# Expert attention with ten score tiles for a head and a pair of experts instead of twelve

## The chip, the core and the metric

One core of one Trainium2 chip runs the whole program in one launch. The metric is the device time of an execution in microseconds (us). TensorE is called PE (its weight loads PEld), VectorE DVE, ScalarE ACT, GpSimd POOL, SyncE SP.

## What is computed

A tower of five layers on 16 images of 1024 tokens with 64 features: a patch embedding, a linear attention, a routed feed-forward layer, a softmax attention, and last the expert attention, the only one that the change touches. Its reference, cut (b images, n = 4 heads, e = 4 experts a head, s = 1024 tokens, d = 16):

```python
sx = einsum('bsh,ndh->bnsd', x, hl_w) + hl_b
q = einsum('bnsd,neod->bneso', sx, wq)          # each expert its own queries
k = einsum('bnsd,nod->bnso', sx, wk); v = einsum('bnsd,nod->bnso', sx, wv)
scores = einsum('bnesd,bntd->bnest', q, k) * d ** 0.5 + causal
qkv = einsum('bnest,bntd->bnesd', softmax(scores), v)
qkv = where(sx == 0, 0.0, qkv)
# then: softmax gate over experts, mix + residual, layernorm, two fc layers,
# layernorm, softmax gate over heads; h = h + result
```

## The kernel before

The 64 heads (16 images x 4) run through one software pipeline. The scores of a head are made twice. In the *query* orientation (queries on the partitions, `query_tile`, L1707) DVE takes from each row its maximum (`maximum`, L2040); the maxima are turned by PE ("m" jobs), copied by ACT and written by SP into a row of the q operand, so that in the *key* orientation (keys on the partitions, `key_tile`, L1730) the scores come out with the maximum already subtracted. ACT takes the exponential of these (`probabilities`, L1924), POOL zeroes the upper triangle of a diagonal block (`causal` on POOL, L2277), and PE multiplies with the values (`values`, L1746) into the bank `ps_o`. In the query orientation the causal mask is added by four bf16 matmuls (`causal` on PE, L1719). Query tiles belong to the next head (g + 1), key tiles to the present one.

A tile is 128 rows by up to 512 columns for two experts (two PSUM banks); j = 0, 1 is the pair of experts. Block row `qb` or `kb` (0 to 7) and column half `c` give a block; only blocks at or under the diagonal exist, and those on it are 128, 256, 384 or 512 columns wide. `KEY_STEPS` and `QUERY_STEPS` list twelve blocks each, so a head has NTILE = 24 periods p. In period p PE issues key tile p, query tile p of the next head, on even p the values of step p/2 - 2, and a small job if one stands there. Three slots (`ring`) take key and query tiles in turn: key tile p uses the slot of query tile p-2 and waits for maximum p-2 (`s1_max`); query tile p uses that of key tile p-1 and waits for exponential p-1 (`s2_exp`). `probs` has three buffers, one a step.

The order of everything else is written out by hand: `SLOT_ITEMS` and `EXTRA_ITEMS` place small jobs at (head of the image, period): "m" maxima to rows, "r" outputs to token rows, "v" values, "x" features of the next image, "q", "k", "s" its projections and seen flags, "fxT", "f1", "f2", "foT", "fg" the layers after the attention. They share the one bank `ps_m`, so a job waits until the one before has been read (`read`). `GATE_AT`, `MIXED_AT` and `OUT_AT` place DVE's steps of the gate and of the two norms, `mixed_at` and `out_at` POOL's. Each engine runs its list in order. SP issues for each head the DMAs of k, the seen flags (`live`) and q (`head_rows`), and the rows of maxima (`head_maxima`).

## Time and profile before

| what | us |
|---|---|
| median of 3 runs (lowest, highest) | 3664.28 (3653.73, 3679.14) |
| the profiled execution, its own time | 3671.64 |
| its span, first to last instruction | 3669.9 |
| expert attention, first to last exponential, within the span | 1337.3 to 3601.0 |

The profile follows one execution. "Busy" is the time in which at least one instruction of an engine runs. Matmuls are pipelined, so a busy PE is not a PE at its peak, and the start of a step to the start of the next tells more than its length. A wait is idle time of an engine ahead of an instruction, put down to what ended it. The loop's steady part is read in a stretch from 1480 to 3550 us, which leaves out the first four heads and the last.

### The profile page before, as it was taken

What the parts mean: (1) busy time and instruction counts of PE and PEld (TensorE: products, weight loads), DVE (VectorE), ACT (ScalarE), POOL (GpSimd) and SP (SyncE); (2) the same over time, 40 slices, a digit from 0 to 9 for tenths busy, and PEclk for the clock granted to TensorE, in tenths of its full rate; (3) what the DMA queues carried; (4) which work ended last, traced back from release to release, by engine and by line L of the source; (5) the groups of instructions that cost most, each with busy time, mean ns of one, the idle gap of its engine ahead of it and who ended that gap; (6) DMA issues with size and microseconds to landing.
All of it is one profiled execution on the core that took longest, in us unless ns stands there. A gap on an engine that the chain in (4) does not pass through costs nothing.

```text
span 3669.9 us, 64166 instructions
## 1 busy us (share of the span) xinstructions
...
## 2 busy tenths in 40 slices
...
DMA packets 64278, 132.13 MB, mean 36 GB/s; under 512 B 38233, under 2 KB 38361, under 8 KB 61913
## 3 DMA queue, kind: packets, MB, share of 16 engines
...
q14 instruction: 97, 0.79, 0.1%
...
## 4 chain that ended last, share of the span: by engine, by line
PE 39%; DVE 14%; ACT 7%; issue 4%; POOL 1%; SPq 0%; DMA 0%; POOLq 0%; DVEq 0%
PE exp_ps_o L1746 11%; PE exp_ring L1730 9%; DVE exp_neg_max L2040 8%; PE exp_ring L1707 7%; ACT exp_probs L1924 5%; PE exp_ps_m L1777 3%; PE exp_ring L1719 2%; DVE exp_oT L2065 1%; PE exp_ps_m L1833 1%; PE exp_ps_m L1761 1%; PE exp_ps_m L1799 1%; PE exp_ps_m L1794 1%; ACT exp_fT L1959 1%; PE exp_ps_m L1809 1%; DVE exp_q_lo L2077 1%
## 5 line engine op out<-in xcount | busy, mean ns | idle before, releaser
L2040 DVE TENSOR_REDUCE exp_neg_max<-exp_ring 128x2 f32<-128x1024 f32 (+3 forms) x1536 | 1448.0, 952 | 306.6 <-PE exp_ring L1719 196.6
L1924 ACT ACTIVATE exp_probs<-exp_ring 128x1024 f32<-128x1024 f32 (+3 forms) x1536 | 1225.0, 808 | 675.4 <-PE exp_ring L1730 667.9
L2277 POOL TENSOR_SCALAR_AFFINE_SELECT exp_probs<-exp_probs 128x256 f32<-128x256 f32 x1024 | 415.4, 406 | 1234.2 <-ACT exp_probs L1924 1229.1
L1730 PE MATMUL exp_ring<-exp_q,exp_k 64*128 64x512 f32 (+3 forms) x3072 | 719.0, 445 | 57.8 <-DVE exp_neg_max L2040 48.2
L1707 PE MATMUL exp_ring<-exp_k,exp_q 63*128 63x512 f32 (+3 forms) x3072 | 607.5, 381 | 98.7 <-ACT exp_probs L1924 72.4
L1746 PE MATMUL exp_ps_o<-exp_probs,exp_v 128*32 128x512 f32 (+3 forms) x6144 | 667.8, 507 | 3.7 <-POOL exp_probs L2277 3.0
L1730 PEld LDWEIGHTS exp_ring<-exp_q,exp_k 64*128 64x128 f32 x3072 | 306.5, 185 | 647.5 <-DVE exp_neg_max L2040 321.6
L1707 PEld LDWEIGHTS exp_ring<-exp_k,exp_q 63*128 63x128 f32 x3072 | 307.9, 190 | 201.7 <-ACT exp_probs L1924 126.3
L1719 PE MATMUL exp_ring<-exp_masks 64*128 64x128 bf16 x4096 | 309.7, 225 | 0.0
L1279 DVE TENSOR_REDUCE att_neg_max<-att_ps_s 128x1 f32<-128x1024 f32 x128 | 156.4, 1224 | 113.7 <-PE att_ps_s L1127 113.7
L1243 ACT ACTIVATE att_probs<-att_ps_s 128x1024 f32<-128x1024 f32 x128 | 131.1, 1024 | 183.7 <-PE att_ps_s L1127 183.7
L2320 POOL TENSOR_TENSOR exp_t_stat<-exp_t_stat,exp_t_half 128x8 f32<-128x8 f32 x128 | 209.1, 1640 | 2.0 <-DVE exp_t_stat L2139 2.0
L1746 PEld LDWEIGHTS exp_ps_o<-exp_probs,exp_v 128*32 128x32 f32 x6144 | 122.6, 108 | 139.4 <-issue 65.9
L1719 PEld LDWEIGHTS exp_ring<-exp_masks 64*128 64x128 bf16 x4096 | 126.9, 97 | 97.2 <-issue 55.7
L1777 PEld LDWEIGHTS exp_ps_m<-f,exp_oT 128*128 128x128 f32 x1024 | 127.0, 195 | 46.7 <-issue 46.7
L1777 PE MATMUL exp_ps_m<-f,exp_oT 128*128 128x84 f32 x1024 | 146.7, 287 | 0.9 <-DVE exp_oT L2065 0.9
L337 POOL TENSOR_TENSOR moe_stat<-moe_stat,neg_half 128x8 f32<-128x8 f32 x16 | 26.2, 1637 | 323.6 <-DVE moe_stat L330 323.6
L1155 PE MATMUL att_ps_o<-att_probs,att_xn 128*64 128x512 f32 x512 | 137.9, 617 | 0.1
L1016 DVE TENSOR_TENSOR moe_h2g<-moe_h,moe_ps_b 128x512 f32<-128x512 f32 x96 | 66.1, 688 | 100.4 <-PE moe_ps_b L809 90.0
L289 DVE COPY h<-tok_ps_h 128x512 f32<-128x512 f32 x16 | 11.1, 691 | 166.1 <-PE tok_ps_h L255 166.1
L242 PE MATMUL tok_ps_e<-tok_x,tok_wt 128*64 128x512 f32 x512 | 114.4, 603 | 0.7 <-ACT tok_wt L273 0.7
L2065 DVE TENSOR_TENSOR exp_oT<-exp_ps_o,exp_live 128x512 f32<-128x512 f32 x128 | 87.7, 685 | 32.2 <-PE exp_ps_o L1746 32.2
...
## 6 DMA issues: line engine op xcount, KB each, us to landing
...
exp_q<-exp_q_hi SPq DMA_DIRECT2D x512, 64.0 KB, 2.3
exp_k<-exp_k_hi SPq DMA_DIRECT2D x128, 128.0 KB, 2.4
exp_q<-exp_q_lo SPq DMA_DIRECT2D x256, 64.0 KB, 2.3
exp_k<-exp_k_lo SPq DMA_DIRECT2D x128, 64.0 KB, 2.4
exp_live<-exp_sees SPq DMA_DIRECT2D x256, 32.0 KB, 2.0
exp_q<-exp_m_rows SPq DMA_DIRECT2D x256, 4.0 KB
...
```

The lines of the kernel that those rows point to most:

```text
L1155: last = nc.tensor.matmul(ps_o[D * k:D * k + D, cols], xn2[q % V4][:, t, 0, :], probs[:, t % 4, cols], start=j == 0, stop=j == PAIRS - 1, ...
L1243: nc.scalar.activation(probs[:, t % 4, :], ps_s[:, 1, :], ACT.Exp).then_inc(s2_exp.sem, 1)
L1279: nc.vector.tensor_reduce(neg_max[:, t:t + 1], ps_s[:, slot, :], axis=AX_X, op=ALU.max, negate=True).then_inc(s1_max.sem, 1)
L1707: last = nc.tensor.matmul(slot[:, e, 0:w], q_in[n][j][64 * e:64 * e + 63, P * qb:P * qb + P], k_in[n][64 * e:64 * e + 63, 512 * c:512 * c ...
L1719: last = nc.tensor.matmul(slot[:, e, cols], masks[rows, 0, part, :], masks[rows, 1, part, :], start=False, stop=part == 1)
L1730: last = nc.tensor.matmul(slot[:, e, 0:w], k_in[n][64 * e:64 * e + 64, P * kb:P * kb + P], q_in[n][j][64 * e:64 * e + 64, q0:q0 + w], star ...
L1746: last = nc.tensor.matmul(ps_o[32 * e:32 * e + 32, q0 - 512 * c:512], v[:, kb, n, :], probs[:, step % 3, e, 0:w], start=kb == 0, stop=step ...
L1777: last = nc.tensor.matmul(ps_m[:, 84 * t:84 * t + 84], oT[:, c, P * t:P * t + P], tw.fw("gate", lo=84 * n, n=84), start=True, stop=True)
L1924: nc.scalar.activation(probs[:, step % 3, 2 * j:2 * j + 2, 0:w], ring[(2 * p) % 3][:, :, 0:w], ACT.Exp, scale=float(DH) ** 0.5).then_inc(s ...
L2040: nc.vector.tensor_reduce(neg_max[:, c, 2 * j:2 * j + 2, qb], ring[(2 * p + 1) % 3][:, :, 0:w], axis=AX_X, op=ALU.max, negate=True).then_i ...
L2277: nc.gpsimd.affine_select(block, block, pattern=[[0, 2], [1, P]], base=0, channel_multiplier=-1, compare_op=ALU.is_ge, fill=zero).then_inc ...
L2320: nc.gpsimd.tensor_tensor(t_stat[:, 1, 2, cols], t_stat[:, 1, 1, cols], t_half[:, cols], ALU.pow).then_inc(s["n_root"], 1)
```

## The change

Each table now lists tiles, of one or two blocks: ten key tiles and ten query tiles, so a head has 20 periods. Key blocks (0,1) and (0,3), and (1,5) and (1,7), lie side by side in a tile of 512 columns. Query blocks (0,0) and (4,1), 128 columns each, and (1,0) and (5,1), 256 each, share a tile. The maximum of a shared query tile is one reduction with two results for each expert, written through a wider buffer `all_max`; its causal masks are four matmuls whose moving operand is repeated for both blocks. Exponentials of a shared key tile are one instruction; POOL selects its two diagonal blocks one after the other; the values of a shared step are two groups of matmuls behind one wait. As 20 is no multiple of 3, slots and buffers of `probs` are now counted on over the heads.

All small jobs get new periods. The features of the next image move from head 1 to head 0, the turning and hidden layer of the mixed outputs ("fxT", "f1", "f2") from head 2 to heads 1 and 2, the output norm from heads 2 and 3 mostly into head 2, the seen flags from head 1 to head 2; the head gate takes two pieces instead of three. SP issues `live` after q, not before it.

```diff
-KEY_STEPS = [(0, 0), (0, 3), (0, 1), (0, 2), (1, 0), (1, 7), (1, 1), (1, 6), (1, 2), (1, 5), (1, 3), (1, 4)]
-QUERY_STEPS = [(3, 0), (0, 0), (7, 0), (1, 0), (4, 0), (2, 0), (5, 0), (4, 1), (6, 0), (5, 1), (7, 1), (6, 1)]
+KEY_TILES = [[(0, 0)], [(0, 1), (0, 3)], [(0, 2)], [(1, 0)], [(1, 6)], [(1, 1)], [(1, 5), (1, 7)], [(1, 2)], [(1, 3)],
+             [(1, 4)]]
+QUERY_TILES = [[(3, 0)], [(0, 0), (4, 1)], [(7, 0)], [(1, 0), (5, 1)], [(4, 0)], [(2, 0)], [(5, 0)], [(6, 0)], [(7, 1)],
+               [(6, 1)]]
...
-SLOT_ITEMS = {1: ("m", 1), 5: ("r", 1), 17: ("r", 0), 19: ("m", 0)}
-EXTRA_ITEMS = {(0, 0): ("v", 0), (0, 3): ("v", 1), (1, 3): ("x", 0), (1, 7): ("x", 1), (1, 9): ("q", 0),
-               (1, 11): ("q", 1), (1, 13): ("k", 0), (1, 15): ("k", 1), (1, 21): ("s", 0), (1, 23): ("s", 1),
-               (2, 3): ("fxT", 0), (2, 7): ("f1", 0), (2, 9): ("f1", 1), (2, 13): ("f2", 0), (2, 15): ("q", 2),
-               (2, 21): ("q", 3), (3, 18): ("foT", 0), (3, 20): ("fg", 0), (3, 21): ("fg", 1), (3, 22): ("fg", 2)}
-GATE_AT = (12, 13, 14, 15, 18, 19)
-MIXED_AT, OUT_AT = ((1, 0), (1, 1), (1, 4), (1, 5)), ((2, 17), (2, 18), (3, 0), (3, 1))
...
+SLOT_ITEMS = {1: ("m", 1), 5: ("r", 1), 11: ("r", 0), 15: ("m", 0)}
+EXTRA_ITEMS = {(0, 0): ("v", 0), (0, 3): ("v", 1), (0, 13): ("x", 0), (0, 17): ("x", 1), (0, 19): ("q", 0),
+               (1, 3): ("q", 1), (1, 9): ("k", 0), (1, 13): ("k", 1), (1, 17): ("fxT", 0), (1, 19): ("f1", 0),
+               (2, 3): ("f1", 1), (2, 7): ("f2", 0), (2, 9): ("s", 0), (2, 13): ("s", 1), (2, 17): ("q", 2),
+               (2, 19): ("q", 3), (3, 9): ("foT", 0), (3, 13): ("m", 0), (3, 15): ("fg", 0), (3, 17): ("fg", 1)}
+GATE_AT = (10, 11, 12, 13, 15, 16)
+MIXED_AT, OUT_AT = ((1, 0), (1, 1), (1, 4), (1, 5)), ((2, 9), (2, 10), (2, 13), (2, 14))
...
             def causal(slot, count, w):
...
+                        at = slot[:, e, 0:count * w].rearrange("p (b w) -> p b w", w=w)[:, :, w - P:w]
+                        mask = masks[rows, 1, part, :].unsqueeze(1).to_broadcast([64, count, P])
+                        last = nc.tensor.matmul(at, masks[rows, 0, part, :], mask, start=False, stop=part == 1)
...
             def key_tile(g, n, p):
+                j, slot = p % 2, ring[2 * (NTILE * g + p) % 3]
+                for c, kb, q0, w, at in key_parts(p // 2)[0]:
+                    for e in range(2):
+                        last = nc.tensor.matmul(slot[:, e, at:at + w], k_in[n][64 * e:64 * e + 64, P * kb:P * kb + P],
+                                                q_in[n][j][64 * e:64 * e + 64, q0:q0 + w], start=True, stop=True)
...
             def maximum(g, p):
+                    out = all_max[:, at:at + 2 * step].rearrange("p (b m) -> p b m", m=step)[:, :, 0:2 * NT]
+                    out = out.rearrange("p b (e t) -> p e b t", t=NT)[:, :, :, 0]
+                    scores = slot[:, :, 0:2 * w].rearrange("p e (b w) -> p e b w", w=w)
+                nc.vector.tensor_reduce(out, scores, axis=AX_X, op=ALU.max, negate=True).then_inc(s["s1_max"], 1)
...
-                            elif p == 22:
+                            elif p == 19:
                                 gate_mix(g - 1, (n - 1) % NH, b)
...
-FG_TILES = ((0, 1, 2), (3, 4, 5), (6, 7))
+FG_TILES = ((0, 1, 2, 3), (4, 5, 6, 7))
...
             def causal(g, p):
+                for part in key_parts(step)[0]:
+                    block = probs[:, (NSTEP * g + step) % 3, 2 * j:2 * j + 2, part[4]:part[4] + P]
+                    last = nc.gpsimd.affine_select(block, block, pattern=[[0, 2], [1, P]], base=0,
+                                                   channel_multiplier=-1, compare_op=ALU.is_ge, fill=zero)
+                last.then_inc(s["s2_mask"], 1)
```

## Rows read from the trace of the kernel before

**Rows 1.** The tile probs: exponentials, count, min/median/max ns, first and last start.
```profile
L1924 ACT ACTIVATE exp_probs<-exp_ring x1536: 362/910/1047, 1337.3 to 3601.0; 128x1024 f32<-128x1024 f32 x192
```
**Rows 2.** Busy time by stretch: us, busy (instructions) by engine, PE clock, DMA.
```profile
1480.00:3550.00 2070.00, 1930.56 (x17443) 969.65 (x17442) 1716.88 (x2529) 1325.00 (x1910) 954.43 (x1579) 0.98 0.22 40
```
**Rows 3.** Waits from 1480 to 3550 us: who <- for whom: total us, times, longest.
```profile
PEld exp_ring L1730 <- DVE exp_neg_max L2040: 301.3, 447, 1.7
DVE exp_neg_max L2040 <- PE exp_ring L1719: 165.4, 317, 1.3
PEld exp_ring L1707 <- ACT exp_probs L1924: 114.6, 282, 1.0
DVE exp_neg_max L2040 <- PE exp_ring L1707: 91.7, 173, 1.8
ACT exp_fg L1970 <- DVE exp_fg L2158: 15.5, 14, 1.1
```
**Rows 4.** Groups by shape, 1200 to 3660 us: maxima; busy us, mean ns, idle before.
```profile
L2040 DVE TENSOR_REDUCE exp_neg_max<-exp_ring 128x2 f32<-128x1024 f32 x768 | 930.0, 1219 | 209.3 <-PE exp_ring L1719 106.9 <-PE exp_ring L1707 99.6 <-issue 0.2
...
L2040 DVE TENSOR_REDUCE exp_neg_max<-exp_ring 128x2 f32<-128x512 f32 x256 | 175.6, 691 | 82.2 <-PE exp_ring L1719 80.9
L2040 DVE TENSOR_REDUCE exp_neg_max<-exp_ring 128x2 f32<-128x256 f32 x256 | 106.7, 417 | 6.4 <-PE exp_ring L1719 4.2
```
**Rows 5.** The same view: exponentials.
```profile
L1924 ACT ACTIVATE exp_probs<-exp_ring 128x1024 f32<-128x1024 f32 x768 | 778.6, 1021 | 357.3 <-PE exp_ring L1730 352.2
L1924 ACT ACTIVATE exp_probs<-exp_ring 128x768 f32<-128x768 f32 x256 | 207.2, 811 | 85.8 <-PE exp_ring L1730 83.6
...
L1924 ACT ACTIVATE exp_probs<-exp_ring 128x256 f32<-128x256 f32 x256 | 96.7, 378 | 128.2 <-PE exp_ring L1730 128.1
```
**Rows 6.** PE in order of time: start us, length, line, operation, shapes.
```profile
2439.32 1.06 PE L1746 MATMUL exp_ps_o<-exp_probs,exp_v 128*32 128x512 f32 x8
2440.32 0.50 PE L1730 MATMUL exp_ring<-exp_q,exp_k 64*128 64x512 f32 x2
2440.66 0.40 PE L1707 MATMUL exp_ring<-exp_k,exp_q 63*128 63x512 f32 x2
...
2443.32 0.33 PE L1730 MATMUL exp_ring<-exp_q,exp_k 64*128 64x128 f32 x2
2443.49 0.28 PE L1707 MATMUL exp_ring<-exp_k,exp_q 63*128 63x128 f32 x2
2443.61 0.29 PE L1719 MATMUL exp_ring<-exp_masks 64*128 64x128 bf16 x4
2443.70 0.42 PE L1730 MATMUL exp_ring<-exp_q,exp_k 64*128 64x384 f32 x2
...
2447.76 0.42 PE L1746 MATMUL exp_ps_o<-exp_probs,exp_v 128*32 128x128 f32 x8
2448.12 0.39 PE L1730 MATMUL exp_ring<-exp_q,exp_k 64*128 64x256 f32 x2
```
**Rows 7.** Groups by shape: query tiles of 384 and 128 columns.
```profile
L1707 PE MATMUL exp_ring<-exp_k,exp_q 63*128 63x384 f32 x512 | 106.2, 387 | 27.8 <-ACT exp_probs L1924 27.6 <-DVE exp_neg_max L2040 0.2
...
L1707 PE MATMUL exp_ring<-exp_k,exp_q 63*128 63x128 f32 x512 | 74.1, 286 | 18.7 <-ACT exp_probs L1924 16.5 <-DVE exp_neg_max L2040 0.4
```
**Rows 8.** Groups by shape: POOL's selects.
```profile
L2277 POOL TENSOR_SCALAR_AFFINE_SELECT exp_probs<-exp_probs 128x256 f32<-128x256 f32 x1024 | 415.4, 406 | 1234.2 <-ACT exp_probs L1924 1229.1
```
**Rows 9.** Groups by shape: two of DVE's small jobs.
```profile
L2123 DVE TENSOR_REDUCE exp_mix<-exp_weighed 128x128 f32<-128x512 f32 x64 | 65.2, 1018 | 1.6 <-POOL exp_weighed L2297 1.6
L2077 DVE SCALAR_TENSOR_TENSOR exp_q_lo<-exp_ps_m,exp_wb,exp_q_hi 128x512 fp32r<-128x512 f32 x62 | 46.2, 745 | 22.5 <-ACT exp_q_hi L1937 20.5
```
**Rows 10.** All engines in order of time, at the stage's start; idle before in brackets.
```profile
1297.87 2.48 SPq L1648 DMA_DIRECT2D exp_live<-exp_sees  x4
...
1310.18 0.80 PE L1707 MATMUL exp_ring<-exp_k,exp_q 63*128 63x512 f32 x2 [14.16 <-DMA exp_q<-exp_q_hi]
```
**Rows 11.** SP's waits from 1480 to 3550 us, columns as in group 3.
```profile
SPq L1664 <- ACT exp_m_rows L1943: 1161.1, 116, 15.1
```

167 lines of the change are left out of this document (88 added, 79 removed).

## The prediction

> **What bounds the kernel now.** I read the stages first. The loop over 64 heads of expert attention runs from the first exponential at 1337.3 us to the last at 3601.0 us [rows 1]: 2263.7 us, 35.37 us a head, 62% of the span. In its steady part, 1480 to 3550 us, PE is busy 1930.6 of 2070.0 us, DVE 1716.9, ACT 1325.0, POOL 954.4, at a granted clock of 0.98 of full speed, the upper level [rows 2]. PE's 93% is not a full engine, since matmuls overlap in it; DVE's 83% leaves 353 us idle, which is 6.0 us in each of the 58.5 heads of the stretch (2070 / 35.37).
>
> Then the waits. DVE's maxima wait 165.4 + 91.7 us for query tiles of PE, while PE's weight loads wait 301.3 us for those maxima and 114.6 us for exponentials [rows 3]. (A load's wait also covers time in which matmuls before it still run, so these are upper ends.) The reader is to see a loop that closes on itself: three ring slots, key tile p may start only when maximum p-2 has freed its slot, query tile p only when exponential p-1 has. No engine is full; each loses time when the other's period is the longer one. So the time of a head is the instructions of PE or DVE plus what the 24 uneven periods waste.
>
> **The change, part by part.**
>
> *DVE.* Narrow query blocks share a tile: blocks of 2x128 and of 2x256 columns. Per head two pairs of maxima of 256 elements (417 ns each) become two of 512 (691), and two pairs of 512 become two of 1024 (1219) [rows 4]: 2 x (834-691) + 2 x (1382-1219) = 612 ns. The elements stay, four instructions' fixed part goes, about 150 ns each. Over 64 heads: 39 us.
>
> *ACT.* Four pairs of exponentials of 768 and 256 elements (811 + 378 ns) become four of 1024 (1021) [rows 5]: 4 x 168 = 0.67 us a head. ACT has slack (64% busy), so I count it at nothing by itself; the work that hides it is PE's and DVE's.
>
> *PE.* Its own steps, from start to next start [rows 6]: values of 512 columns 1.00 us (2439.32 to 2440.32), of 128 0.36 (2447.76 to 2448.12), so of 384 about 0.79 by interpolation; key tiles 0.34 (512) and 0.17 (128), so 0.28 (384). A merged step streams the same columns and pays the fixed part once. Values: 2 steps x (0.79+0.36-1.00) = 0.30. Keys: 4 x (0.28+0.17-0.34) = 0.44. Queries: a 128-wide tile takes 0.12 and its four mask matmuls 0.09 up to the next tile (2443.49, 2443.61, 2443.70). Merged, the eight mask matmuls of two tiles become four of double width; what that saves is not shown by a row. Its bounds are nothing and a whole tile's 0.21; I take half, 0.1, for each of 4 tiles: 0.4. Together 1.1 us a head, bounds 0.7 to 1.6.
>
> *Waits.* Query tiles of 384 and 128 columns stand beside the 128-wide key tiles (0,3) and (1,7) in the old order: their key tile is over before the exponential ahead has ended. PE waits 27.6 + 16.5 us for ACT there [rows 7], 0.69 us a head; those key tiles vanish. Bounds 0 and 0.69, since the same widths stand at one more step each and some of the wait moves on to the neighbours; I take 0.3.
>
> *POOL.* The 16 selects of a head stay (406 ns each, [rows 8]); a merged tile has two, so its values can be released 0.41 us later. Values come two steps behind, over 3 us, and POOL is 46% busy: counted at nothing. Without that cover it would be 4 x 0.41 = 1.6 us a head.
>
> *Small jobs.* PE's feature, projection, hidden-layer, head-gate and transpose jobs, with their ACT copies, DVE rests and POOL norms, move earlier or closer; each keeps its instructions, except that the head gate is issued in two pieces, not three. Three places matter. (a) End of a head: the reduction of the gate mix (1018 ns) and, in two heads of four, a rest of q (745 ns) [rows 9] now stand between the last maximum and the next head's first, with the late maxima. Before, a maximum stood between them. Queued behind them on DVE is maximum 0, and for that waits key tile 2. The exposed part lies between 0 and 1.02 + 0.37 = 1.4 us; DVE's idle 6.0 us a head takes up most, I take 0.2. (b) The transpose of maxima ("m",0) of head 3 stands one period behind the copy that it needs, not seven; the sum before the output norm waits behind a select and a gate product on POOL. Each is once an image; 0 to about 1.5 us an image, I take 0.1 a head. (c) ACT waits 15.5 us for the head gate's subtraction in 14 images [rows 3], now asked for a period later: 0 to 0.28 us a head back, I take 0.1.
>
> *SP.* The four live DMAs go behind the twelve of q. At the stage's start PE sits idle 14.16 us for q, with 2.48 us of live issues in front of it [rows 10]: 2.5 us once. In the loop, SP waits 1161.1 us for maxima rows [rows 11], so its issues are hidden. New is that in head 2 SP waits for the seen flags of tile 13, and behind that stand head 3's maxima rows, asked for at tile 15. The live issues take 2.5 us, two periods some 3.4, so they are over by then; and from tile 15 the rows have five periods to the next head, as they had from tile 19 of 24. Exposed, the live issues would cost at most 2.5 us in each of 16 images.
>
> Sum: -1.1 (PE) - 0.3 (waits) + 0.2 (a) + 0.1 (b) - 0.1 (c) = -1.2 us a head; x 64 = -77, and -3 at the start (2.5, and 0.6 of DVE in the tiles ahead of the loop): -80. The profiled execution took 3671.6 us (span 3669.9 and 1.7 around it): 3592. The median of the runs shown is 7.4 lower, so 3584.
>
> DVE's 0.6 is not added: PE's and DVE's savings fall in the same periods. A second way to the number: if DVE's idle time keeps its share of a period, 6.0 x 20/24 = 5.0, a head takes 29.35 - 0.61 + 5.0 = 33.7, that is -1.6; if it stays 6.0, -0.6. My 1.2 lies between.
>
> **The rivals.**
>
> *Slots held longer (slower).* A merged tile occupies its slot for one long instruction where two short ones would have freed it in turns. For the query tiles the hold grows by 274 and 528 ns, two of each a head, 1.60 us; for the key tiles by 210 ns over the 768-wide one, four a head, 0.84 [rows 4, 5]. All of it exposed is +2.44 - 1.1 = +1.3 us a head; it decides from 45% exposed. At three quarters: +0.7 x 64 = 45, 3709. For it: PE's loads wait for exactly these instructions [rows 3]. Against: the 1219 ns form is the commonest already (768 of 1536 maxima), and a slot that is held longer is also asked for less often. The Trainium skill states such a rule (Perfetto Trace Analysis, Optimizing Scalar/DVE Operations): where these engines aren't saturated but cause bubbles on others, breaking instructions up may let work finish sooner. By it this change goes the wrong way and the rival's 3709 is its time; with DVE 83% busy the trace so far leaves it open. The same section puts the per-instruction cost of DVE on PSUM at about 125 ns; by that DVE would save 0.5 us a head, 32 us, where the rows say 39.
>
> *Hidden (same).* PE's savings land in periods where PE waits for DVE anyway, and (a) eats half of DVE's 0.6: -0.3 x 64 - 3 = -22, 3642. For it: 301.3 us of waits for DVE. Against: DVE itself idles 257 us for PE's query tiles, so shorter PE steps must reach it.
>
> *Idle falls with the periods (larger gain).* -1.6 x 64 - 3 = -105, 3559; with the whole 0.69 of rows 7, some 3530.
>
> **How the numbers follow.** Forecast, 3540 to 3625: 0.55. Larger gain, below 3540: 0.15. Hidden, 3628 to 3690: 0.20. Slots held longer, above 3700: 0.10. One per cent of 3664 (37 us) is about what a measurement of this kernel can tell from no change: faster 0.70, same 0.20, slower 0.10. The range 3520 to 3655 leaves out some 0.05 below and 0.15 above, and its ends come from the bounds: 1.6 of PE and the whole 0.69 of waits are -2.3 a head, 3664 - 150, a little outside; PE's 0.7 less 0.4 for (a), twice what I take, and 0.15 for (b), with no wait given back, is -0.15 a head, 3655.
>
> **What would show it.** 20 maxima and 20 exponentials a head, of 1280 each in all; groups of 512 and 1024 elements at 691 and 1219 ns (a slower reduction over two blocks would break the DVE term); 3072 mask matmuls, 1024 of them over 256 columns; key and value steps of 0.34 and 1.00 us for merged tiles; a head of about 34.2 us; DVE's waits for query tiles no larger; the wait for ACT at query tiles lower. The forecast fails if PE's waits for maxima at the start of a head grow by more than 1 us, or if merged steps take as long as the two that they replace.

## The result and the profile after

The changed kernel takes 3504.07 us (median of 4 runs, 3493.81 to 3509.15), the kernel before 3659.01 us beside it: ratio 0.9575, 95% interval 0.9545 to 0.9605. That is 155 us less where 80 were forecast, and below the range of 3520 to 3655. Its profiled execution took 3501.54 us.

The loop is shorter by as much. (The two profiled executions lie 170 us apart; the other 15 us come ahead of the loop, and the experiments say why.) The tile of the exponentials, columns as in [rows 1]:

```profile
L1947 ACT ACTIVATE exp_probs<-exp_ring x1280: 570/1024/1082, 1322.0 to 3430.5; 128x1024 f32<-128x1024 f32 x147, 128x512 f32<-128x512 f32 x36
```

From 1322.0 to 3430.5 us the loop lasts 2108.5 us, 32.95 us a head, against 2263.7 us and 35.37: 2.43 us a head, 155 us. The exponentials are 1280 instead of 1536. The steady stretch, columns as in [rows 2]:

```profile
1480.00:3390.00 1910.00, 1792.77 (x16367) 931.37 (x16363) 1673.62 (x2270) 1288.65 (x1662) 943.17 (x1564) 0.99 0.23 43
```

In 58.0 heads (1910 / 32.95) DVE is busy 28.9 us a head, about 0.5 less than before, and idle 4.1, not 6.0. Four of the waits that answer to [rows 3], from 1480 to 3390 us:

```profile
PEld exp_ring L1754 <- DVE exp_all_max L2073: 260.2, 368, 1.6
...
DVE exp_all_max L2073 <- PE exp_ring L1746: 123.4, 264, 1.5
...
PEld exp_ring L1731 <- ACT exp_probs L1947: 57.2, 108, 0.8
DVE exp_all_max L2073 <- PE exp_ring L1731: 51.3, 119, 0.7
```

DVE's waits for query tiles fell from 257 to 175 us, those of PE's weight loads at query tiles for exponentials from 114.6 to 57.2 us. Maxima and exponentials by shape, columns as in [rows 4]:

```profile
L1947 ACT ACTIVATE exp_probs<-exp_ring 128x1024 f32<-128x1024 f32 x1024 | 1042.5, 1023 | 413.2 <-PE exp_ring L1754 410.9
...
L2073 DVE TENSOR_REDUCE exp_all_max<-exp_ring 128x2 f32<-128x1024 f32 x768 | 927.3, 1215 | 122.0 <-PE exp_ring L1746 62.2 <-PE exp_ring L1731 57.0
...
L2073 DVE TENSOR_REDUCE exp_all_max<-exp_ring 128x2 f32<-128x768 f32 x256 | 243.7, 952 | 43.0 <-PE exp_ring L1746 37.0
...
L2073 DVE TENSOR_REDUCE exp_all_max<-exp_ring 128x4 f32<-128x1024 f32 x128 | 156.3, 1222 | 38.0 <-PE exp_ring L1746 37.5
...
L1947 ACT ACTIVATE exp_probs<-exp_ring 128x512 f32<-128x512 f32 x256 | 152.2, 595 | 145.7 <-PE exp_ring L1754 145.7
...
L2073 DVE TENSOR_REDUCE exp_all_max<-exp_ring 128x4 f32<-128x512 f32 x128 | 88.4, 691 | 13.2 <-PE exp_ring L1746 13.2
```

A reduction with four results takes as long as one with two over as many elements (1222 and 1215 ns, 691 as before), so DVE's instructions are as forecast. PE in order of time (start us, length, line; L1754 keys, L1731 queries, L1746 masks, L1769 values, L1792 a small job), with a maximum and a step of the shared kind:

```profile
2182.02 0.50 PE L1754 MATMUL exp_ring<-exp_q,exp_k 64*128 64x512 f32 x2
2182.36 0.40 PE L1731 MATMUL exp_ring<-exp_k,exp_q 63*128 63x512 f32 x2
...
2182.82 0.40 PE L1792 MATMUL exp_ps_m<-exp_ident_r,exp_m_cols 128*4 128x128 f32 x4
...
2183.15 0.50 PE L1754 MATMUL exp_ring<-exp_q,exp_k 64*128 64x384 f32 x4
...
2183.64 0.44 PE L1731 MATMUL exp_ring<-exp_k,exp_q 63*128 63x128 f32 x4
2183.92 0.39 PE L1746 MATMUL exp_ring<-exp_masks 64*128 64x256 bf16 x4
...
2184.24 1.06 PE L1769 MATMUL exp_ps_o<-exp_probs,exp_v 128*32 128x512 f32 x8
2184.36 0.69 DVE L2073 TENSOR_REDUCE exp_all_max<-exp_ring 128x4 f32<-128x512 f32 x1 [0.20 <-PE exp_ring L1746]
...
2185.24 0.50 PE L1754 MATMUL exp_ring<-exp_q,exp_k 64*128 64x384 f32 x4
...
2185.58 0.38 PE L1731 MATMUL exp_ring<-exp_k,exp_q 63*128 63x128 f32 x4
...
2190.84 1.07 PE L1769 MATMUL exp_ps_o<-exp_probs,exp_v 128*32 128x384 f32 x16
...
2191.85 0.49 PE L1754 MATMUL exp_ring<-exp_q,exp_k 64*128 64x512 f32 x2
```

A shared key tile takes 0.34 us (2185.24 to 2185.58) and a shared value step 1.01 (2190.84 to 2191.85), as forecast. The rows also show what the prediction did not look for. In the odd period that begins at 2182.02 PE issues keys, queries, masks and a small job, and the next period begins 1.13 us later, within a maximum of 1.21 us. In the even period at 2183.15 the values come on top, and the next begins 2.09 us later, far beyond the maximum of 0.69 us there: PE's own work sets it. (Weight loads wait 0.19 us for an exponential and 0.21 us for POOL within it.)

At the stage's start the wait for q is 11.47 us instead of 14.16 [rows 10], with the issues of live moved behind q:

```profile
1293.94 2.80 SPq L1682 DMA_DIRECT2D exp_live<-exp_sees  x4
...
1295.92 0.80 PE L1731 MATMUL exp_ring<-exp_k,exp_q 63*128 63x512 f32 x2 [11.47 <-DMA exp_q<-exp_q_hi]
```

### The profile page after: what moved, and what is told of

Read it like the earlier page. It is cut to its first block, busy times and chain, and to the rows that moved or that the text cites. A ratio compares the mean times of both kernels' runs of the same rounds, so it can differ in the third digit from the quotient of the medians.

```text
span 3499.7 us, 61478 instructions
## 1 busy us (share of the span) xinstructions
PE 3071.6 (88%) x24258; PEld 1635.1 (47%) x24258; DVE 2505.4 (72%) x3640; ACT 1913.4 (55%) x2502; POOL 1269.3 (36%) x1904
## 4 chain that ended last, share of the span: by engine, by line
PE 40%; DVE 14%; ACT 6%; issue 3%; POOL 1%; SPq 0%; DMA 0%; POOLq 0%; DVEq 0%
PE exp_ps_o L1769 12%; PE exp_ring L1754 10%; DVE exp_all_max L2073 8%; PE exp_ring L1731 6%; ACT exp_probs L1947 4%; PE exp_ps_m L1800 3%; PE exp_ring L1746 3%; PE exp_ps_m L1784 1%; PE exp_ps_m L1822 1%; DVE exp_mix L2155 1%; PE exp_ps_m L1856 1%; PE exp_ps_m L1817 1%; DVE exp_lg L2141 1%; PE exp_ps_m L1832 1%; PE exp_ps_m L1792 1%
## 5 line engine op out<-in xcount | busy, mean ns | idle before, releaser
L2073 DVE TENSOR_REDUCE exp_all_max<-exp_ring 128x2 f32<-128x1024 f32 (+3 forms) x1280 | 1411.0, 1111 | 216.3 <-PE exp_ring L1746 150.0
L1947 ACT ACTIVATE exp_probs<-exp_ring 128x1024 f32<-128x1024 f32 (+1 forms) x1280 | 1187.8, 937 | 558.9 <-PE exp_ring L1754 556.6
L1754 PE MATMUL exp_ring<-exp_q,exp_k 64*128 64x512 f32 (+3 forms) x3072 | 645.8, 427 | 79.9 <-DVE exp_all_max L2073 74.9
L1769 PE MATMUL exp_ps_o<-exp_probs,exp_v 128*32 128x512 f32 (+3 forms) x6144 | 640.9, 506 | 0.9 <-POOL exp_probs L2310 0.6
L1731 PE MATMUL exp_ring<-exp_k,exp_q 63*128 63x512 f32 (+3 forms) x3072 | 547.3, 372 | 61.6 <-ACT exp_probs L1947 43.1
L1754 PEld LDWEIGHTS exp_ring<-exp_q,exp_k 64*128 64x128 f32 x3072 | 280.9, 185 | 581.1 <-DVE exp_all_max L2073 281.2
L1731 PEld LDWEIGHTS exp_ring<-exp_k,exp_q 63*128 63x128 f32 x3072 | 290.9, 190 | 127.7 <-ACT exp_probs L1947 67.4
L1746 PE MATMUL exp_ring<-exp_masks 64*128 64x128 bf16 (+1 forms) x3072 | 261.6, 244 | 0.0
L1769 PEld LDWEIGHTS exp_ps_o<-exp_probs,exp_v 128*32 128x32 f32 x6144 | 136.5, 110 | 176.8 <-issue 142.1
L1746 PEld LDWEIGHTS exp_ring<-exp_masks 64*128 64x128 bf16 x3072 | 96.2, 97 | 113.8 <-issue 93.6
L693 POOL TENSOR_TENSOR lin_stat<-lin_stat,lin_half 128x16 f32<-128x16 f32 x8 | 23.2, 2909 | 244.7 <-DVE lin_stat L591 244.7
```

Of the source, the lines that this page charges most:

```text
L1731: last = nc.tensor.matmul(slot[:, e, w * i:w * i + w], q_in[n][j][64 * e:64 * e + 63, P * qb:P * qb + P], k_in[n][64 * e:64 * e + 63, 512 ...
L1746: last = nc.tensor.matmul(at, masks[rows, 0, part, :], mask, start=False, stop=part == 1)
L1754: last = nc.tensor.matmul(slot[:, e, at:at + w], k_in[n][64 * e:64 * e + 64, P * kb:P * kb + P], q_in[n][j][64 * e:64 * e + 64, q0:q0 + w] ...
L1769: last = nc.tensor.matmul(ps_o[32 * e:32 * e + 32, q0 - 512 * c:512], v[:, kb, n, :], probs[:, (NSTEP * g + step) % 3, e, at:at + w], star ...
L1947: nc.scalar.activation(probs[:, (NSTEP * g + step) % 3, 2 * j:2 * j + 2, 0:w], ring[2 * (NTILE * g + p) % 3][:, :, 0:w], ACT.Exp, scale=fl ...
L2073: nc.vector.tensor_reduce(out, scores, axis=AX_X, op=ALU.max, negate=True).then_inc(s["s1_max"], 1)
```

## The experiments

The stages ahead of the loop hold the same instructions in all these kernels and still bring its first exponential to between 1320.0 and 1346.7 us, so single times differ by up to 27 us for no reason in the loop. (The ratio is to runs of the kernel before on the same chip.) Next to the time, the loop of the profiled execution is therefore compared, and in it the mean length of heads 0, 1, 2 and 3 of an image: from a head's first exponential to the next one's, over 13 images, worked out from the starts in the trace. In a head without a stretch at the lower clock these lengths repeat within 0.08 us from image to image; head 3 of the kernel before is the exception and takes either 34.47 or 35.36 us, for a reason given below. The last column is the time in the loop in which the granted clock was 0.5, the 1.2 GHz level; the first 11 to 15 us of the loop, at this level in every kernel, are left out of it.

| kernel | tiles | time, us | ratio to before, 95% | loop, us | heads 0, 1, 2, 3, us | low clock, us |
|---|---|---|---|---|---|---|
| before | 12 | 3664.28 | 1 | 2263.7 | 35.32, 35.65, 36.51, 35.61 | 75 |
| after | 10 | 3504.07 | 0.9575 (0.9545 to 0.9605) | 2108.5 | 32.93, 33.27, 35.39, 31.51 | 48 |
| ten_old_places | 10 | 3667.62 | 1.0019 (0.9994 to 1.0043) | 2272.9 | 39.60, 35.56, 35.37, 33.13 | 164 |
| twelve_new_places | 12 | 3608.40 | 0.9853 (0.9818 to 0.9889) | 2206.0 | 34.94, 35.49, 34.67, 34.07 | 27 |
| r0_even | 10 | 3494.07 | 0.9546 (0.9518 to 0.9573) | 2103.1 | 33.50, 33.39, 33.86, 31.66 | 0 |
| mix_18 | 10 | 3486.41 | 0.9516 (0.9474 to 0.9558) | 2080.3 | 32.92, 32.87, 34.44, 30.87 | 17 |
| head3_odd | 12 | 3642.71 | 0.9956 (0.9931 to 0.9981) | 2223.9 | 36.04, 35.63, 34.93, 33.37 | 41 |
| jobs_even | 10 | 3516.18 | 0.9616 (0.9573 to 0.9658) | 2117.0 | 32.91, 33.25, 34.11, 33.32 | 10 |
| exp_apart | 10 | 3505.65 | 0.9596 (0.9544 to 0.9648) | 2097.8 | 32.99, 33.34, 34.28, 31.63 | 10 |
| max_apart | 10 | 3522.13 | 0.9631 (0.9593 to 0.9670) | 2104.8 | 33.04, 33.26, 35.04, 31.50 | 34 |
| masks_apart | 10 | 3505.45 | 0.9568 (0.9517 to 0.9620) | 2100.7 | 32.96, 33.28, 34.76, 31.51 | 24 |
| ten_old_odd | 10 | 3640.39 | 0.9935 (0.9910 to 0.9960) | 2230.5 | 36.24, 35.65, 35.61, 33.36 | 99 |
| mix_and_rows | 10 | 3475.53 | 0.9496 (0.9461 to 0.9531) | 2065.8 | 32.93, 32.88, 33.26, 30.91 | 0 |
| mix_and_r12 | 10 | 3494.88 | 0.9548 (0.9504 to 0.9591) | 2089.6 | 33.52, 33.04, 33.85, 31.09 | 0 |
| rows_at_10 | 10 | 3504.91 | 0.9553 (0.9496 to 0.9610) | 2101.9 | 34.55, 33.52, 33.27, 31.06 | 0 |
| even_apart | 10 | 3508.26 | 0.9562 (0.9519 to 0.9605) | 2098.5 | 33.93, 33.43, 33.26, 31.64 | 0 |

**Tiles and places apart.** Two kernels do one half of the change each. `ten_old_places` has the ten tiles; jobs and steps keep their old order, at old periods times 20/24, live goes ahead of q again (this diff and those that follow are cut to the lines that matter, "..." marks a cut):

```diff
-SLOT_ITEMS = {1: ("m", 1), 5: ("r", 1), 11: ("r", 0), 15: ("m", 0)}
+SLOT_ITEMS = {1: ("m", 1), 5: ("r", 1), 14: ("r", 0), 16: ("m", 0)}
+EXTRA_ITEMS = {(0, 0): ("v", 0), (0, 3): ("v", 1), (1, 3): ("x", 0), (1, 7): ("x", 1), (1, 9): ("q", 0),
+               (1, 11): ("q", 1), (1, 12): ("k", 0), (1, 13): ("k", 1), (1, 17): ("s", 0), (1, 19): ("s", 1),
+               (2, 3): ("fxT", 0), (2, 6): ("f1", 0), (2, 8): ("f1", 1), (2, 11): ("f2", 0), (2, 13): ("q", 2),
+               (2, 17): ("q", 3), (3, 15): ("foT", 0), (3, 17): ("fg", 0), (3, 18): ("fg", 1)}
...
```

> Ten tiles, but every small job, DVE and POOL step at its old place scaled from 24 to 20 periods, and live before q again. Theory (gaps): PE loses 0.4 to 0.5 us at an even query tile, waiting for an exponential, whenever the odd period before holds no small job; the change has 6 such odd periods in an image, this kernel 18. 12 more x 0.4 to 0.5 us x 16 images = +77 to +96: 3580 to 3600 us. Rival (tiles alone): fewer periods and fewer, wider instructions make the whole gain wherever the jobs stand: 3504 within 15.

`twelve_new_places` has the twelve tiles, and the new places times 24/20:

```diff
-SLOT_ITEMS = {1: ("m", 1), 5: ("r", 1), 17: ("r", 0), 19: ("m", 0)}
+SLOT_ITEMS = {1: ("m", 1), 5: ("r", 1), 13: ("r", 0), 19: ("m", 0)}
+EXTRA_ITEMS = {(0, 0): ("v", 0), (0, 3): ("v", 1), (0, 15): ("x", 0), (0, 21): ("x", 1), (0, 23): ("q", 0),
+               (1, 3): ("q", 1), (1, 11): ("k", 0), (1, 15): ("k", 1), (1, 21): ("fxT", 0), (1, 23): ("f1", 0),
+               (2, 3): ("f1", 1), (2, 9): ("f2", 0), (2, 11): ("s", 0), (2, 15): ("s", 1), (2, 21): ("q", 2),
+               (2, 23): ("q", 3), (3, 11): ("foT", 0), (3, 15): ("m", 0), (3, 19): ("fg", 0), (3, 21): ("fg", 1)}
...
```

> Twelve tiles as before, but the jobs, DVE and POOL steps at the new places scaled from 20 to 24 periods, the head gate in two pieces, live after q. Theory (gaps): 14 empty odd periods in an image where the kernel before has 16, so 2 x 0.4 x 16 = -13 us: about 3646 (3630 to 3655). Rival (places): the moved jobs make the part of the gain that was not forecast, some 75 us: 3580. Rival (tiles alone): 3659, no change.

The loops of the two:

```profile
L1947 ACT ACTIVATE exp_probs<-exp_ring x1280: 570/1019/1047, 1341.4 to 3614.3; 128x1024 f32<-128x1024 f32 x147, 128x512 f32<-128x512 f32 x36
```

```profile
L1924 ACT ACTIVATE exp_probs<-exp_ring x1536: 367/910/1045, 1338.1 to 3544.1; 128x1024 f32<-128x1024 f32 x192
```

Both sides missed. Ten tiles with the old order bring nothing (2272.9 us), new places with twelve tiles 57.7 us, and the tiles on top of these 97.5. So the places are a part of their own, and a condition for the rest. Part of the condition is the clock: head 0 of `ten_old_places` takes 39.4 us with 10.2 us at the lower level in most images, and 36.47 us in the one that has 3.4 us of it; that is at least 3 us an image, some 45 us of the loop. For the rest the places can be counted. The old order needs twelve odd periods in head 1 for its jobs, ten tiles have ten, and all periods were scaled alike; so 12 jobs of an image stand on even periods in `ten_old_places` (r0 and m0 in four heads, k0, two of f1, one of fg), next to none in the changed kernel (v0 alone, at period 0 in all of them). In exchange 18 odd periods of an image hold no job, against 6 in the changed kernel. The theory (gaps) of the expectation saw this second half alone.

**One job, and one reduction.** Two small edits of the changed kernel.

```diff
-SLOT_ITEMS = {1: ("m", 1), 5: ("r", 1), 11: ("r", 0), 15: ("m", 0)}
+SLOT_ITEMS = {1: ("m", 1), 5: ("r", 1), 12: ("r", 0), 15: ("m", 0)}
```

> The changed kernel with one job moved by one period: token rows of half 0 (r, 0) at period 12 instead of 11, in all 64 heads, so that odd period 11 is empty and an even one has values and a job. Same instructions. Theory (gaps): +0.5 us a head at query tile 12, 64 x 0.5 = +32: 3536 (3525 to 3545). Rival (tiles alone): 3504, no change.

```diff
-                            elif p == 19:
+                            elif p == 18:
                                 gate_mix(g - 1, (n - 1) % NH, b)
```

> The changed kernel with DVE's reduction of the gate mix at period 18 instead of 19, so that maximum 19 stands between it and the late maxima. Same instructions. Theory: the DVE work piled up at the end of a head makes PE wait at key tile 2 of the next head (steps from the maxima transposes to the next key tile: 102 us in all where 115 undisturbed ones take 38); half to nine tenths of it comes back, 0.5 to 0.9 us a head: 3446 to 3472. Rival: DVE's total binds and the order does nothing: 3504.

`r0_even` seemed to refute the price of an even period, since the time did not rise. The heads show two things that cancel: heads 0, 1 and 3 are longer, by 0.57, 0.12 and 0.15 us, and head 2 is shorter by 1.53, because a stretch at the lower clock is gone from it. (In head 2 the even period itself costs nothing: 33.86 us here, 33.87 in the heads 2 of `max_apart` below that have no such stretch.) `mix_18` gains 0.40 and 0.64 us in heads 1 and 3 and nothing in head 0, less than expected.

The stretch in head 2 of the changed kernel, DVE and PE in order of time:

```profile
2203.18 0.97 DVE L2083 CAST exp_m_cols<-exp_all_max 128x16 fp32r<-128x16 f32 x1
...
2204.17 1.21 DVE L2073 TENSOR_REDUCE exp_all_max<-exp_ring 128x2 f32<-128x1024 f32 x1
...
2205.30 0.73 DVE L2115 TENSOR_SCALAR exp_sees<-exp_ps_m,exp_no_feature 64x512 bf16<-64x512 f32 x1
...
2206.06 0.67 DVE L2168 TENSOR_REDUCE exp_t_stat<-exp_t_sq 128x32 f32<-128x512 f32 x1
...
2206.65 1.20 DVE L2073 TENSOR_REDUCE exp_all_max<-exp_ring 128x2 f32<-128x1024 f32 x1
...
2207.91 0.79 PE L1754 MATMUL exp_ring<-exp_q,exp_k 64*128 64x512 f32 x2 [1.42 <-DVE exp_all_max L2073]
...
2209.30 1.93 PE L1769 MATMUL exp_ps_o<-exp_probs,exp_v 128*32 128x384 f32 x16
...
2212.70 0.50 PE L1754 MATMUL exp_ring<-exp_q,exp_k 64*128 64x512 f32 x2
```

Between the maxima at 2204.17 and 2206.65 DVE has the seen flags (0.73 us) and a step of the output norm (0.67 us). The next key tile waits for that maximum until 2207.91, and PE then issues at half speed: keys 0.79 us instead of 0.50, the values 1.93. Ahead of all this stands DVE's copy of the early maxima at 2203.18, with 0.97 us; in heads 0 and 3 it takes 0.17 (why, stands below). Busy time by stretch and the granted clock (the figure ahead of DMA's share) say the same:

```profile
2205.00:2207.50 2.50, 1.17 (x12) 0.51 (x8) 2.50 (x5) 1.34 (x3) 0.25 (x1) 1.00 0.05 11
2207.50:2209.00 1.50, 1.09 (x6) 0.57 (x8) 1.50 (x3) 0.51 (x2) 0.98 (x1) 0.64 0.20 47
2209.00:2211.20 2.20, 2.20 (x24) 0.73 (x22) 1.50 (x4) 0.78 (x1) 2.20 (x2) 0.50 0.08 19
2211.20:2213.00 1.80, 1.80 (x16) 1.06 (x14) 0.85 (x1) 1.22 (x2) 1.35 (x3) 0.96 0.00 0
```

PE was busy 1.17 of 2.50 us before the clock fell to 0.50. What that costs is seen inside one kernel: in `max_apart` ten of 13 images have the stretch in head 2 and take 35.39 us for it, three have none and take 33.87. It is 1.5 us an image. The Trainium skill (TensorE: Matmul & The Clock Gate, Part 1) says that a clock gate passes half of the array's pulses when PE has not been busy, and that runs of one kernel differ in it. The trace agrees with the first, 0.50 behind a stretch in which PE was busy 1.17 of 2.50 us; for the second it shows that images of one run differ, as these ten and three do.

**Head 3's jobs.** In the kernel before, foT and two pieces of the head gate stand on even periods of head 3 (18, 20, 22). `head3_odd` moves these in the kernel before, `jobs_even` brings two of them back in the changed one.

```diff
-               (2, 21): ("q", 3), (3, 18): ("foT", 0), (3, 20): ("fg", 0), (3, 21): ("fg", 1), (3, 22): ("fg", 2)}
+               (2, 21): ("q", 3), (3, 13): ("r", 0), (3, 15): ("m", 0), (3, 17): ("foT", 0), (3, 19): ("fg", 0),
+               (3, 21): ("fg", 1)}
...
```

> Twelve tiles as before; only the small jobs of head 3 of each image are placed anew, all on odd periods (r0 13, m0 15, foT 17, head gate in two pieces at 19 and 21 instead of 18 and 20 to 22; the last three steps of the output norm on POOL two periods earlier). Theory 'even periods': an even period has values on PE (1.0 us) on top of key and query tile and mask (0.8), so a job there costs its length; in the trace before, head 3's periods 18, 20 and 22 last 2.59, 2.46 and 2.27 us where head 1's last 1.19, 1.79 and 1.52, and with twelve tiles at the new places head 3 took 34.07 us against 35.61. So -1.5 to -1.9 us in each of 15 images: -23 to -29, some 3634 to 3640 against 3663. The prediction's own reading (moved jobs cost the same anywhere, steps (a) to (c) add +0.2 a head): 3663 or slightly above.

```diff
-               (2, 19): ("q", 3), (3, 9): ("foT", 0), (3, 13): ("m", 0), (3, 15): ("fg", 0), (3, 17): ("fg", 1)}
+               (2, 19): ("q", 3), (3, 14): ("foT", 0), (3, 16): ("fg", 0), (3, 17): ("fg", 1)}
```

> The changed kernel with three jobs of head 3 put back as they stood before: foT at period 14, m0 at 15, the two pieces of the head gate at 16 and 17 (instead of 9, 13, 15, 17), so two of them stand on even periods beside values. Theory 'even periods': +0.7 to +1.0 us for each of the two, 15 times, so +21 to +30: 3525 to 3534 against 3504; more if PE's pause brings a stretch at the lower clock. Rival (places are free): 3504.

```profile
L1925 ACT ACTIVATE exp_probs<-exp_ring x1536: 362/911/1031, 1346.5 to 3570.5; 128x1024 f32<-128x1024 f32 x192
```

```profile
L1947 ACT ACTIVATE exp_probs<-exp_ring x1280: 569/1023/1046, 1333.8 to 3450.9; 128x1024 f32<-128x1024 f32 x147, 128x512 f32<-128x512 f32 x36
```

Head 3 moves as the theory has it: 35.61 to 33.37 us in the one, 31.51 to 33.32 in the other (27 us in 15 images, 21 to 30 expected). The second is free of the lower clock; of the first, only some 1.1 us belong to the places, as the next section works out. The loops move otherwise, 39.8 us down and 8.5 up, because the lower clock moved as well: it left all images of head 2 in the one and most in the other (36.51 to 34.93 and 35.39 to 34.11), and came into head 0 in `head3_odd`. The times, 16 us down and, by ratios whose intervals overlap, 15 us up, hold the stages ahead of the loop as well, 9 and 12 us longer in the profiled executions. How a job on an even period costs is seen in `jobs_even`, PE in order of time:

```profile
2252.79 0.50 PE L1731 MATMUL exp_ring<-exp_k,exp_q 63*128 63x512 f32 x2 [0.30 <-ACT exp_probs L1947]
...
2253.22 1.07 PE L1769 MATMUL exp_ps_o<-exp_probs,exp_v 128*32 128x512 f32 x8
...
2254.22 0.66 PE L1807 MATMUL exp_ps_m<-ident,exp_y 128*128 128x128 f32 x4
...
2254.80 0.50 PE L1754 MATMUL exp_ring<-exp_q,exp_k 64*128 64x512 f32 x2
...
2256.14 0.40 PE L1792 MATMUL exp_ps_m<-exp_ident_r,exp_m_cols 128*4 128x128 f32 x4 [0.60 <-ACT exp_fT L1983]
```

The values begin at 2253.22, foT (L1807) at 2254.22, and only at 2254.80 the next key tile: the job's 0.58 us are added whole. Then m0's transposes (L1792) wait 0.60 us more until ACT has read the bank. So two readings were open: the even period, or the near neighbour in the shared bank. (A job that moves to an even period also leaves an odd one empty, here 9 and 13; that third reading is taken up at the end.)

**The merges undone.** Three kernels undo one merge each and keep the ten tiles.

```diff
-                nc.scalar.activation(probs[:, (NSTEP * g + step) % 3, 2 * j:2 * j + 2, 0:w],
+                for part in key_parts(step)[0]:
+                    at, to = part[4], part[4] + part[3]
+                    last = nc.scalar.activation(probs[:, (NSTEP * g + step) % 3, 2 * j:2 * j + 2, at:to],
```

> The changed kernel with two exponentials for each shared key tile instead of one (widths 768 and 256 as before, behind the same wait and with one release); ACT pays 4 x 168 ns = 0.67 us a head more. The prediction counted ACT at nothing: 3504, within 5 us. Rival (the exponential is in the loop of slots, each of the four delays a release): +0.67 x 64 = 43, 3547.

```diff
+                    nc.vector.tensor_reduce(out[:, :, 0:1], scores[:, :, 0:1], axis=AX_X, op=ALU.max, negate=True)
+                    out, scores = out[:, :, 1:2], scores[:, :, 1:2]
                 nc.vector.tensor_reduce(out, scores, axis=AX_X, op=ALU.max, negate=True).then_inc(s["s1_max"], 1)
```

> The changed kernel with two maxima for each shared query tile instead of one; DVE pays 4 x 150 ns = 0.6 us a head more. The prediction did not add DVE's term to PE's: if it is hidden, 3504 to 3515. Rival (DVE is what sets the periods of shared tiles): +0.61 x 64 = 39, 3543.

```diff
+                        for i in range(count):
+                            last = nc.tensor.matmul(slot[:, e, w * i + w - P:w * i + w], masks[rows, 0, part, :],
+                                                    masks[rows, 1, part, :], start=False,
+                                                    stop=part == 1 and i == count - 1)
```

> The changed kernel with eight mask matmuls of 128 columns for a shared query tile instead of four of 256. The prediction gave the merging of the masks about 0.1 us for each of 4 tiles (bounds 0 and 0.21): +0.1 x 4 x 64 = +26, loop 2134, if PE's steps set the periods of these tiles; rival (DVE's maximum of 1.2 us sets them, PE's extra 0.1 lies beside it): 0 to +5, loop 2108 to 2114.

None of the merges is worth much by itself. In heads 0, 1 and 3, which the lower clock leaves alone, the exponentials apart cost 0.06, 0.07 and 0.12 us of their 0.67, the maxima 0.11, -0.01 and -0.01 of 0.61, the masks 0.03, 0.01 and 0.00. (`max_apart` takes some 20 us longer by its ratio, with a loop that is 3.7 us shorter; its first exponential comes 21.6 us later, in stages that the edit does not touch.) In all three both pieces still have one release, so they price the instructions saved, and not an earlier release. What is left to pay is that a head has four periods fewer; this is by elimination, as the merges were not undone together.

**The old order again, and the best version.** `ten_old_odd`, its diff against `ten_old_places`:

```diff
-SLOT_ITEMS = {1: ("m", 1), 5: ("r", 1), 14: ("r", 0), 16: ("m", 0)}
+SLOT_ITEMS = {1: ("m", 1), 5: ("r", 1), 13: ("r", 0), 15: ("m", 0)}
-               (1, 13): ("k", 1) ... (2, 13): ("q", 2) ... (3, 15): ("foT", 0)
+               (1, 14): ("k", 1) ... (2, 14): ("q", 2) ... (3, 16): ("foT", 0)
```

> Ten tiles with the jobs in the old order, as in ten_old_places, but the two jobs that every head has at the end stand on odd periods again: outputs to rows at 13 instead of 14, maxima to rows at 15 instead of 16; to make room, k1 and q2 go from 13 to 14 and foT from 15 to 16, once an image each. Theory 'even periods': in ten_old_places the six periods 12 to 17 of a head took 10.8, 12.4, 10.6 and 11.0 us in heads 0 to 3, in the changed kernel 9.0, 10.2, 12.4 and 9.2; about -1.5 us in each head less what three jobs now cost on even periods (3 x 0.9 an image): -3.3 us an image, loop some 50 us shorter, 2220 us, 3615; down to 2160 if the stretch at the lower clock at the start of head 0 (63 us lost) goes too. Rival (it is the order and crowding of the jobs, not the parity of the periods): no change, loop 2273 us, 3668.

```profile
L1947 ACT ACTIVATE exp_probs<-exp_ring x1280: 570/1024/1043, 1336.9 to 3567.5; 128x1024 f32<-128x1024 f32 x147, 128x512 f32<-128x512 f32 x36
```

The loop fits (2230.5 us, 2220 expected), but by luck, as its parts do not: heads 1, 2 and 3 are even 0.1 to 0.2 us longer, where 1.5 less was expected in each head, and head 0 alone is 3.36 us shorter, with 65 us less at the lower clock in the whole loop. In heads 1 and 2 the near neighbour is seen: m0 at 15 now stands one period behind k1 or q2 at 14, and PE waits 0.9 us for DVE to have read the bank, in every image (12.5 and 12.6 us in 14 images). So the neighbour was not yet excluded.

```diff
-                            elif p == 19:
+                            elif p == 18:
                                 gate_mix(g - 1, (n - 1) % NH, b)
-               (2, 9): ("s", 0), (2, 13): ("s", 1), ...
+               (2, 9): ("s", 0), (2, 11): ("s", 1), (2, 13): ("r", 0), ...
```

> The changed kernel with two edits: the sum of the gate mix on DVE at period 18, not 19, and in head 2 the outputs to rows behind the seen flags (s0 at 9, s1 at 11, r0 at 13, not s0, r0, s1), so that maxima to rows at 15 don't follow a job that waits for DVE's rest of s1. Theory: no stretch at the lower clock in head 2 (24 us lost in the changed kernel) and the mix's 13 us: loop 2070 us, some 3466. If the lower clock comes from elsewhere: -13 to -18 alone, 3486 to 3491.

```profile
L1947 ACT ACTIVATE exp_probs<-exp_ring x1280: 570/1024/1081, 1346.7 to 3412.5; 128x1024 f32<-128x1024 f32 x147, 128x512 f32<-128x512 f32 x36
```

`mix_and_rows` beats both kernels: 3475.53 us (3466 expected), ratio 0.9496 (0.9461 to 0.9531) against 0.9575 (0.9545 to 0.9605), and its loop is 2065.8 us where 2070 was expected. Behind its first 15 us nothing of the loop is at the lower clock, and head 2 falls from 35.39 to 33.26 us: 1.5 us of it is the clock, and 0.6 the order of its jobs, as heads 2 of `mix_18` without a stretch take 33.86.

```diff
-SLOT_ITEMS = {1: ("m", 1), 5: ("r", 1), 11: ("r", 0), 15: ("m", 0)}
+SLOT_ITEMS = {1: ("m", 1), 5: ("r", 1), 12: ("r", 0), 15: ("m", 0)}
-                            elif p == 19:
+                            elif p == 18:
```

> The changed kernel with the two single edits already timed put together: outputs to rows at period 12 in every head and the sum of the gate mix at 18. Theory: r0 on an even period costs some 0.3 us a head but kept the clock up; the sum of the two is 2103 - 13 = 2090 us of loop, 3480. If both edits mended the same stretch at the lower clock: no better than either, 3486 to 3494.

The loop is 2089.6 us, as the sum of the single edits had it (2090); the time, 3494.88 us, lies above the 3480 expected and close to the rival's 3486 to 3494, with a first exponential that comes 19 us later than that of the changed kernel. Heads 0, 1 and 3 are 0.59, 0.16 and 0.18 us longer than in `mix_and_rows`: that is r0 at 12.

**Even period or near neighbour.** Both kernels start from `mix_and_rows`.

```diff
-SLOT_ITEMS = {1: ("m", 1), 5: ("r", 1), 11: ("r", 0), 15: ("m", 0)}
+SLOT_ITEMS = {1: ("m", 1), 5: ("r", 1), 10: ("r", 0), 15: ("m", 0)}
+               (2, 10): None
...
```

> mix_and_rows with outputs to rows (r0) at period 10 instead of 11 in heads 0, 1 and 3. In head 0 the jobs next to it stand at 5 and 13, in heads 1 and 3 one stands at 9 (k0, foT). Theory 'even period': the job's 0.55 us lies on PE's longest period, +0.3 to +0.6 us in each of the three heads. Theory 'near jobs' (one bank, the next job waits until it is read): head 0 unchanged at 32.93, heads 1 and 3 longer by 0.3 to 0.8 (32.88 and 30.91 before the edit).

```diff
-               (0, 13): ("x", 0) ... (1, 9): ("k", 0) ... (3, 9): ("foT", 0)
+               (0, 14): ("x", 0) ... (1, 8): ("k", 0) ... (3, 8): ("foT", 0)
```

> mix_and_rows with three jobs on even periods: in head 1 k0 at 8 instead of 9 and in head 3 foT at 8 instead of 9, each three periods from the jobs on both sides, in head 0 x0 at 14 instead of 13, one period ahead of m0. Theory 'even period': all three heads longer by 0.3 to 0.7 us, the length of the job. Theory 'near jobs': heads 1 and 3 unchanged at 32.88 and 30.91, head 0 longer by 0.5 to 1.0.

```profile
L1947 ACT ACTIVATE exp_probs<-exp_ring x1280: 570/1023/1101, 1337.8 to 3436.2; 128x1024 f32<-128x1024 f32 x147, 128x512 f32<-128x512 f32 x36
```

In `even_apart` heads 1 and 3, whose moved job has no neighbour nearer than three periods, are 0.55 and 0.73 us longer, head 0 1.00; head 2, which was not touched, stays at 33.26. In `rows_at_10` head 0, without a neighbour, grows most (1.62), heads 1 and 3 by 0.64 and 0.15. The near neighbour is not needed, though it has a price of its own (0.9 us in `ten_old_odd`). What the move does is seen in head 1 of `even_apart`, PE in order of time:

```profile
2175.30 0.74 PE L1784 MATMUL exp_ps_m<-exp_xs,exp_wx 128*128 128x512 f32 x2
2175.97 0.39 PE L1754 MATMUL exp_ring<-exp_q,exp_k 64*128 64x256 f32 x2
...
2176.42 0.40 PE L1754 MATMUL exp_ring<-exp_q,exp_k 64*128 64x512 f32 x2
...
2177.30 0.44 PE L1731 MATMUL exp_ring<-exp_k,exp_q 63*128 63x384 f32 x2 [0.48 <-ACT exp_probs L1947]
```

The job k0 (L1784) lies behind the values of period 8 and delays key tile 9, to 2175.97. Period 9, now empty, is over after 0.45 us; but at 2176.42 PE is ahead of ACT, and query tile 10 waits for an exponential until 2177.30. From the starts of the key tiles, period 8 is 0.65 us longer than in `mix_and_rows`, 9 is 0.76 shorter and 10 again 0.65 longer. So the price has two parts, the job behind the values and the wait behind the odd period left empty, and no run has one without the other. In `rows_at_10` periods 10 and 12 grow by the same 1.05 and 0.72 us in heads 0 and 3, while period 11 gives back 1.18 and 1.59; in head 0, periods 14 and 15 add another 1.06. The price thus depends on what the odd period had cost, and lies between nothing (head 2 of `r0_even`) and 1.6 us.

## Why the prediction was wrong, step by step

The direction was right, the size was not: -2.43 us a head where -1.2 was forecast. **The step that failed is "Small jobs"**, with its sum of (a) +0.2, (b) +0.1 and (c) -0.1. It said that a job keeps its instructions wherever it stands, and priced three places. `twelve_new_places` measures this part: 57.7 us of loop, -0.90 us a head (places first, tiles after them; in the other order the tiles bring nothing). What the step left out:

- Parity. Three jobs of an image stood behind the values on even periods and left them. The opposite edit costs +1.81 us in head 3 (`jobs_even`), and `even_apart` shows that the place is enough. `head3_odd` has -2.24 there: some 0.5 of it is the clock and 0.6 the third point below, which leaves 1.1 for the places, bank and parity together (at m0, PE waited 0.6 us for the bank before, 9.0 us in 14 images). In [rows 6] the two kinds of period stand side by side: the value steps of 1.06 and 0.42 us there belong to even ones.
- The clock. The prediction read a granted clock of 0.98 as full speed. In the loop before, 75 us ran at the lower level, 27 in `twelve_new_places`; head 2 took 37.51 us in the eight of 13 images that had such a stretch and 34.93 in the others. After, 48 us are left, all in head 2, and at 1.5 us an image they still cost some 21 us.
- POOL beside DVE. POOL was counted at nothing. In nine of 13 images of head 3 before, DVE's copy of the maxima takes 1.10 us, in the other four 0.17:

```profile
1883.65 1.09 POOL L2332 TENSOR_TENSOR exp_y<-exp_y,f 128x512 f32<-128x512 f32 x1
1883.67 1.10 DVE L2051 CAST exp_m_cols<-exp_neg_max 128x16 fp32r<-128x16 f32 x1
...
2027.74 0.17 DVE L2051 CAST exp_m_cols<-exp_neg_max 128x16 fp32r<-128x16 f32 x1
```

  A step of the output norm on POOL has begun 0.02 us ahead of the long copies, and at most 0.01 us ahead of the short ones; a long copy ends when that step does. Without the lower clock, head 3 takes 35.36 us with the long copy and 34.47 with the short one, so it cost some 0.6 us an image. In `twelve_new_places` the copy takes 0.17 us in all of them. No run moves POOL's step alone.

(a) by itself was sized well: the reduction a period earlier gives back 0.40 and 0.64 us in heads 1 and 3 and none in head 0 (`mix_18`), where 0.2 with bounds 0 and 1.4 was taken. (b) names a loss in head 3, which became the shortest head by 1.4 us; its transposes wait 0.16 us an image for their copy (2.2 us in 14 images), 0.04 us a head, and the wait of the sum before the output norm was not tried apart. (c) ACT's wait for the head gate no longer stands among the waits: 0.27 us a head at most, 0.1 taken.

**Tiles** were forecast at -1.4 (PE -1.1, waits -0.3) and brought 97.5 us on top of the new places, -1.52 a head. The sum is near, its terms are not, so its nearness is luck:

- PE's keys and values took what was forecast, 0.34 and 1.01 us. Queries and masks were over-sized: 0.4 forecast, no more than 0.03 a head comes back when the mask matmuls are taken apart.
- Waits were under-sized, and put down to the wrong cause. Weight loads at query tiles waited 114.6 us for exponentials [rows 3], 1.96 a head, and now 57.2, 0.99 a head; that is about -1.0, an upper end since matmuls before them may still run (PE's own idle time there fell from 65.8 to 36.8 us, -0.5 a head). The bound of 0.69 came from the rows of two widths of matmul [rows 7] and left the loads and the other widths out. Nor are the narrow key tiles the cause, as the kernels with half of the change show, from 1480 to 3550 and to 3500 us (`ten_old_places`, `twelve_new_places`):

```profile
PEld exp_ring L1731 <- ACT exp_probs L1947: 155.5, 264, 1.1
```

```profile
PEld exp_ring L1707 <- ACT exp_probs L1924: 110.7, 240, 1.0
```

  That is 2.7 and 1.9 us a head: ten tiles alone do not shorten these waits. PE waits there where the odd period ahead holds no job: in the kernel before, the query tile of period 10 waits 0.41 and 0.68 us in heads 0 and 3, whose period 9 is empty, and not in heads 1 and 2, where a job stands in it. The changed kernel has 6 empty odd periods in an image where 16 were, and this needs tiles and places together.
- DVE's -0.61 is there in the instructions and was rightly not added: `max_apart` gives 0.03 a head over heads 0, 1 and 3. ACT was counted at nothing and is worth about 0.08 of its 0.67 (`exp_apart`). POOL's selects take 415 ns; the loads of the value steps wait 9.2 us for them in the whole loop, 0.14 us a head.

**SP** at the start: 2.7 us less waiting, 2.5 forecast.

**The rivals.** Slots held longer fell with the time, 3504 where it had 3709: the loads' waits for maxima went from 5.15 to 4.49 us a head [rows 3], though PE's own idle time for them rose from 0.79 to 1.24 (46.0 and 72.2 us). No run here shows the Trainium skill's rule on breaking up instructions (Perfetto Trace Analysis, Optimizing Scalar/DVE Operations), since the pieces in `exp_apart` and `max_apart` have one release and nothing behind them can start sooner; in heads 0, 1 and 3 these two are between 0.01 us shorter and 0.12 us longer. Hidden fell too. The larger gain was nearest, 3530 at its end: DVE's idle time did fall further than with the number of periods, to 4.08 us a head where 20/24 would make it 5.0, since job places and clock added to it.
